# One-hot tables of a graph network made in batches of four by tensor-tensor comparisons

## What was changed

Groups come in batches of four. One tensor-tensor comparison makes `f_hot_key` for four groups, and one makes `f_hot_lo`. The ramp `iota` holds each number four times in a row, and the keys are spread over the width with a stride of zero, so in the table the batch is the innermost dimension; a matmul reads its own group with a step of four elements, for `f_hot_lo` in the weight load and for `f_hot_key` in the moving operand. Two batches are held where four groups were. The tables of a gathered tile become one tensor-scalar comparison for the first chunk (128 wide) and five tensor-tensor comparisons for the other 18 (64 wide each), read with a step of four in the matmuls. Besides, `gamma` and `beta` and the constant `ones` move to memory that is given back after the first part; the parameters come in two DMAs, and one copy fills `places`.

```diff
-HOTS = 4
+HB = 4
+RING = 2
...
-        self.iota = mem.sb("iota", [P, KW], F16)
+        self.iota = mem.sb("iota", [P, KW, HB], F16)
-        self.chunk_dst = mem.sb("chunk_dst", [P, CC * GP])
+        self.chunk_dst = mem.sb("chunk_dst", [P, CC * GP], F16)
...
+def ring(g):
+    return g // HB % RING
...
+HOT_BATCH = [(0, 1)] + [(j, min(j + HB, CH)) for j in range(1, CH, HB)]
+HOT_OF = [b for b, (start, end) in enumerate(HOT_BATCH) for _ in range(start, end)]
+HB_N = len(HOT_BATCH)
...
-        self.hot_key = sb("f_hot_key", [P, HOTS, KW], F16)
-        self.hot_lo = sb("f_hot_lo", [P, HOTS, P], F16)
+        self.hot_key = sb("f_hot_key", [P, RING, KW, HB], F16)
+        self.hot_lo = sb("f_hot_lo", [P, RING, P, HB], F16)
-        self.hot_dst = sb("f_hot_dst", [P, sum(CHUNK_WIDTH)], F16)
+        self.hot_first = sb("f_hot_first", [P, P], F16)
+        self.hot_dst = sb("f_hot_dst", [P, HB_N - 1, P // 2, HB], F16)
...
         def count(strip, g):
-            pe.wait_ge(self.hot_done, 2 * n + 2)
+            if g % HB == 0:
+                pe.wait_ge(self.hot_done, strip.s * (2 * SG // HB) + 2 * (g // HB) + 2)
             nc.tensor.matmul(self.ps_build[:, g // 2 % 2, (g % 2) * KW:(g % 2 + 1) * KW],
-                             self.hot_lo[:, g % HOTS, :], self.hot_key[:, g % HOTS, :],
+                             self.hot_lo[:, r, :, g % HB], self.hot_key[:, r, :, g % HB],
...
         def add_chunk(strip, j):
-            pe.wait_ge(self.dst_hot, m + 1)
+            pe.wait_ge(self.dst_hot, tiles * HB_N + HOT_OF[j] + 1)
+            hot_t = self.hot_first[:] if j == 0 else self.hot_dst[:, HOT_OF[j] - 1, :, (j - 1) % HB]
...
-                        self.hot_dst[:, HOT_COL[j]:HOT_COL[j] + CHUNK_WIDTH[j]],
-                        start=(j == 0 and part == 0), stop=(j == CH - 1 and part == 1))
+                        hot_t, start=(j == 0 and part == 0), stop=(j == CH - 1 and part == 1))
...
         def hot(strip, g):
+            if g % HB:
+                return
-            wait(dve, self.counted, n - HOTS + 1)
-            nc.vector.tensor_scalar(self.hot_key[:, g % HOTS, :], sh.iota[:, 0:KW], sh.key_t[:, bass.ds(n, 1)], None,
-                                    ALU.is_equal).then_inc(self.hot_done, 1)
-            nc.vector.tensor_scalar(self.hot_lo[:, g % HOTS, :], sh.iota[:, 0:P], sh.lo_t[:, bass.ds(n, 1)], None,
-                                    ALU.is_equal).then_inc(self.hot_done, 1)
+            wait(dve, self.counted, n - (RING - 1) * HB)
+            for hot_t, column, width in ((self.hot_key, sh.key_t, KW), (self.hot_lo, sh.lo_t, P)):
+                nc.vector.tensor_tensor(hot_t[:, r], sh.iota[:, 0:width, :],
+                                        column[:, bass.ds(n, HB)].unsqueeze(1).to_broadcast([P, width, HB]),
+                                        ALU.is_equal).then_inc(self.hot_done, 1)
...
         def hot_chunk(strip, j):
-            wait(dve, self.chunk_done, m - CH + 1)
-            nc.vector.tensor_scalar(self.hot_dst[:, HOT_COL[j]:HOT_COL[j] + CHUNK_WIDTH[j]], sh.iota[:, 0:CHUNK_WIDTH[j]],
-                                    sh.chunk_dst[:, bass.ds((strip.s - 1) * CH + j, 1)], None,
-                                    ALU.is_equal).then_inc(self.dst_hot, 1)
+            if j == 0:
+                wait(dve, self.chunk_done, (tiles - 1) * CH + 1)
+                nc.vector.tensor_scalar(self.hot_first[:], self.places[:], sh.chunk_dst[:, bass.ds(col, 1)], None,
+                                        ALU.is_equal).then_inc(self.dst_hot, 1)
+            elif (j - 1) % HB == 0:
+                start, end = HOT_BATCH[HOT_OF[j]]
+                n = end - start
+                wait(dve, self.chunk_done, (tiles - 1) * CH + end)
+                nc.vector.tensor_tensor(self.hot_dst[:, HOT_OF[j] - 1, :, 0:n], sh.iota[:, 0:P // 2, 0:n],
+                                        sh.chunk_dst[:, bass.ds(col, n)].unsqueeze(1).to_broadcast([P, P // 2, n]),
+                                        ALU.is_equal).then_inc(self.dst_hot, 1)
```

More of the change, by code:

```diff
@@ L76, in __init__ @@
         self.ident16 = mem.sb("ident16", [P, P], F16)
-        self.ones = mem.sb("ones", [P, P])
         self.eps = mem.sb("eps", [P, 1])
-        self.iota = mem.sb("iota", [P, KW], F16)
-        self.vec = mem.sb("vec", [P, 6, D])
+        self.iota = mem.sb("iota", [P, KW, HB], F16)
+        self.vec = mem.sb("vec", [P, 4, D])
         self.key_t = mem.sb("key_t", [P, GW * GP], F16)
@@ L113, in __init__ @@
         sb, sem, ps = part.sb, part.sem, part.ps
+        shared.ones = sb("p_ones", [P, P])
         self.unscale = sb("p_unscale", [P, LAYERS])
@@ L116, in __init__ @@
         self.bound = sb("p_bound", [P, LAYERS])
+        self.affine = sb("p_affine", [P, 2, D])
         self.vec_abs = sb("p_vec_abs", [P, 6 * D])
@@ L191, in magnitudes @@
                                 0x7FFFFFFF, None, ALU.bitwise_and).then_inc(self.abs_done, 1)
-        self.link(dve, nc.vector.tensor_scalar(
-            self.vec_abs[:].bitcast(I32), vec[:].rearrange("p v d -> p (v d)").bitcast(I32), 0x7FFFFFFF, None,
-            ALU.bitwise_and))
+        for first, part in ((0, vec), (4 * D, self.affine)):
+            flat = part[:].rearrange("p v d -> p (v d)")
+            self.link(dve, nc.vector.tensor_scalar(
+                self.vec_abs[:, first:first + flat.shape[1]].bitcast(I32), flat.bitcast(I32), 0x7FFFFFFF, None,
+                ALU.bitwise_and))
         self.link(dve, nc.vector.tensor_reduce(self.vec_max[:], self.vec_abs[:].rearrange("p (v d) -> p v d", v=6),
@@ L230, in scales @@
         link(nc.vector.tensor_tensor(self.c_root[:], self.c_root[:], self.w_unscale[:], ALU.mult))
-        for row, factor in ((1, self.after[:, 1:2]), (2, self.after[:, 2:3]), (4, self.scale[:, 0:1]),
-                            (5, self.scale[:, 0:1])):
+        for row, factor in ((1, self.after[:, 1:2]), (2, self.after[:, 2:3])):
             link(nc.vector.tensor_scalar(vec[:, row, :], vec[:, row, :], factor, None, ALU.mult))
+        for row in range(2):
+            link(nc.vector.tensor_scalar(self.affine[:, row, :], self.affine[:, row, :], self.scale[:, 0:1], None,
+                                         ALU.mult))
     def split_weights(self, dve):
@@ L283, in pieces @@
     def pieces(self, dve, it):
-        nc, vec, xn = self.nc, self.sh.vec, self.x_norm[it % 2]
+        nc, affine, xn = self.nc, self.affine, self.x_norm[it % 2]
         hi, lo = (self.hp[:, 0, it * PT:(it + 1) * PT, part, :] for part in range(2))
@@ L288, in pieces @@
         dve.wait_ge(self.x_normed, it + 1)
-        self.link(dve, nc.vector.tensor_tensor(xn, xn, vec[:, 4:5, :].to_broadcast([P, PT, D]), ALU.mult))
-        self.link(dve, nc.vector.tensor_tensor(xn, xn, vec[:, 5:6, :].to_broadcast([P, PT, D]), ALU.add))
+        self.link(dve, nc.vector.tensor_tensor(xn, xn, affine[:, 0:1, :].to_broadcast([P, PT, D]), ALU.mult))
+        self.link(dve, nc.vector.tensor_tensor(xn, xn, affine[:, 1:2, :].to_broadcast([P, PT, D]), ALU.add))
         self.link(dve, nc.vector.tensor_scalar_max(hi, xn, 0.0))
@@ L368, in _ @@
             sp.dma_start(sh.vec[:].rearrange("p v d -> p (v d)"),
-                         vectors.rearrange("p v d -> p (v d)")).then_inc(params_in, 16)
+                         vectors[:, 0:4, :].rearrange("p v d -> p (v d)")).then_inc(params_in, 16)
+            sp.dma_start(feat.affine[:].rearrange("p v d -> p (v d)"),
+                         vectors[:, 4:6, :].rearrange("p v d -> p (v d)")).then_inc(params_in, 16)
             for it in range(BATCHES):
@@ L384, in _ @@
             nc.gpsimd.memset(sh.ident[:], 0.0).then_inc(made, 1)
-            nc.gpsimd.iota(sh.iota[:], pattern=[[1, KW]], base=0, channel_multiplier=0,
+            nc.gpsimd.iota(sh.iota[:], pattern=[[1, KW], [0, HB]], base=0, channel_multiplier=0,
                            allow_small_or_imprecise_dtypes=True).then_inc(made, 1)
@@ L475, in _ @@
             nc.vector.tensor_copy(row_i[:], row_f[:]).then_inc(rows_ready, 1)
-            dve.wait_ge(params_in, 16)
+            dve.wait_ge(params_in, 32)
             feat.magnitudes(dve)
@@ L897 @@
 CHUNKS_END, GATHER_OUT_AT = NT - 8, NT - 7
-HOT_COL = [sum(CHUNK_WIDTH[:j]) for j in range(CH)]
+HOT_BATCH = [(0, 1)] + [(j, min(j + HB, CH)) for j in range(1, CH, HB)]
+HOT_OF = [b for b, (start, end) in enumerate(HOT_BATCH) for _ in range(start, end)]
+HB_N = len(HOT_BATCH)
 LEAD = 6
@@ L934, in __init__ @@
         self.msg = sb("f_msg", [P, CH, 2 * D], F16)
-        self.hot_dst = sb("f_hot_dst", [P, sum(CHUNK_WIDTH)], F16)
+        self.hot_first = sb("f_hot_first", [P, P], F16)
+        self.hot_dst = sb("f_hot_dst", [P, HB_N - 1, P // 2, HB], F16)
         self.idx = sb("f_idx", [P, 2, CH], I32)
+        self.places = sb("f_places", [P, P], F16)
         self.pace = sb("f_pace", [P, 2])
@@ L1001, in count @@
             n = strip.s * SG + g
+            r = ring(g)
             if g % 2 == 0:
```

(34 more changed lines are left out.)

## What the kernel has to compute

```python
def sage(x, src, dst, Wl, bl, Wr):
    agg = segment_sum(x[src], dst)            # sum over the edges of each node
    deg = segment_sum(ones, dst)
    return (agg / max(deg, 1)) @ Wl.T + bl + x @ Wr.T

h = relu(layernorm(x) * gamma + beta)
x = layernorm(x + sage(h, src, dst, W_l, b_l, W_r))            # layer 0
h = relu(sage(x, ..., W1l, b1l, W1r))                          # layer 1
h = relu(sage(h, ..., W2l, b2l, W2r))                          # layer 2
out = layernorm(x + sage(h, ..., W3l, b3l, W3r))               # layer 3
```

## Where the time went without the edit

| what | value |
|---|---|
| median of 3 runs | 2314.66 us (2311.8 to 2317.34) |
| the profiled execution's span | 2313.4 us |
| mean granted clock of TensorE | 0.945 of full speed |
| busy TensorE / its weight loads | 2049.6 us (89%) / 1804.4 us (78%) |
| busy VectorE | 1246.9 us (54%) |
| busy ScalarE / GpSimd | 553.2 us (24%) / 1280.4 us (55%) |
| matmuls of the count groups | from 191.8 to 850.6 us |

### One profiled run, no edit

The page is one execution under the profiler, slowest core; times in us unless marked ns, Lnnn a source line. Parts: engine busy times, 40 slices in busy tenths (PEclk is TensorE's granted clock), DMA queues, the critical chain, the costliest instruction groups (busy, mean ns, idle before and its releaser), DMA issues. The chain is left out here.

```text
span 2313.4 us, 66193 instructions
## 1 busy us (share of the span) xinstructions
PE 2049.6 (89%) x22544; PEld 1804.4 (78%) x22544; DVE 1246.9 (54%) x5030; ACT 553.2 (24%) x1138; POOL 1280.4 (55%) x1579
## 2 busy tenths in 40 slices
PE   1006998898889897999999999999999999999998
PEld 1003887777778776999999998999999989999997
DVE  6886998798889873333333332333333334444444
ACT  4124554454445441111111111111111111111111
POOL 3303354454445432776666637766666377666663
PEclk8556999999999997999999999999999999999999
DMA  3514545455454465666666656666666566666664
GB/s 130 169 64 110 189 160 179 158 167 185 143 205 152 142 235 196 213 226 215 213 213 213 211 177 234 226 220 217 218 221 219 186 234 238 229 225 226 227 227 138
DMA packets 140907, 448.33 MB, mean 194 GB/s; under 512 B 34880, under 2 KB 91328, under 8 KB 131760
## 3 DMA queue, kind: packets, MB, share of 16 engines
q1 hardware_dynamic: 81088, 283.70, 32.0%
q0 software_dynamic: 59632, 162.22, 23.8%
HBM read 350.56 MB, written 95.25 MB: 193 GB/s over the span
## 5 line engine op out<-in xcount | busy, mean ns | idle before, releaser
L1180 POOL DMA_INDIRECT f_msg<-h_dram,f_idx x1216 | 1163.1, 956 | 336.6 <-issue 305.0
L1087 PE MATMUL f_ps_agg<-f_a,hp 128*128 128x256 f16 (+1 forms) x8232 | 1072.4, 273 | 7.1 <-issue 3.3
L1087 PEld LDWEIGHTS f_ps_agg<-f_a,hp 128*128 128x128 f16 x8232 | 742.8, 99 | 78.6 <-issue 7.6
L1087 PE MATMUL f_ps_build<-f_a,hp 128*128 128x256 f16 (+1 forms) x5096 | 602.6, 269 | 0.0
L1087 PEld LDWEIGHTS f_ps_build<-f_a,hp 128*128 128x128 f16 x5096 | 454.1, 98 | 43.5
L1237 DVE SCALAR_TENSOR_TENSOR f_y<-f_ps_proj,f_c_sum,vec 128x256 f32<-128x256 f32 x196 | 94.5, 482 | 512.8 <-PE f_ps_proj L1036 512.2
L1052 PE MATMUL f_ps_gather<-f_hot_dst,f_msg 128*128 128x64 f16 (+1 forms) x4864 | 350.6, 195 | 21.5 <-DMA f_msg<-h_dram,f_idx 11.6
L1118 ACT ACTIVATE f_a<-f_ps_build 128x392 f16<-128x392 f32 x544 | 270.6, 497 | 365.0 <-PE f_ps_build L1005 353.0
L1052 PEld LDWEIGHTS f_ps_gather<-f_hot_dst,f_msg 128*128 128x128 f16 x4864 | 299.8, 99 | 48.6 <-issue 16.1
L1208 DVE TENSOR_SCALAR f_hot_key<-iota,key_t 128x196 f16<-128x196 f16 x1088 | 300.6, 277 | 53.1 <-PE f_ps_build L1005 35.3
L1210 DVE TENSOR_SCALAR f_hot_lo<-iota,lo_t 128x128 f16<-128x128 f16 x1088 | 291.3, 268 | 1.2 <-issue 1.1
(11 more groups left out here) (127 smaller groups left out, 1011.9 us busy)
## 6 DMA issues: line engine op xcount, KB each, us to landing
f_a<-f_a_dram SPq DMA_DIRECT2D x51, 3136.0 KB
f_a_dram<-f_a SPq DMA_DIRECT2D x17, 3136.0 KB, 10.8
f_msg<-h_dram,f_idx POOLq DMA_INDIRECT x1216
h_dram<-hp SPq DMA_DIRECT2D x147, 128.0 KB
hp<-in_x_dram SPq DMA_DIRECT2D x7, 896.0 KB, 5.5
h_dram<-hp SPq DMA_DIRECT2D x7, 896.0 KB
f_res<-in_x_dram SPq DMA_DIRECT2D x49, 128.0 KB
f_x_dram<-f_res SPq DMA_DIRECT2D x49, 128.0 KB
```

Source lines behind the costliest of these rows:

```text
L1087: last = nc.tensor.matmul(self.ps_sums(strip)[:, k, 0:width], self.hp[:, layer % 2, h, part, k * P:(k + 1) * P], self.a_sb[:, b, h, 0:widt ...
L1180: pool.indirect_dma_start(out=self.msg[:, j, :], out_offset=None, in_=self.h_dram[strip.layer], in_offset=bass.IndirectOffsetOnAxis(ap=sel ...
```

## Forecast, written ahead of the run

The prediction took TensorE to bound the later layers and, once VectorE's work shrank, layer 0 too. From 2314.7 us it took off 82 for layer 0 and 8 for strip 0: 2224 us, range 2198 to 2265.

## Timing with the edit

New time over old: 1.066, so slower.

The changed kernel takes 2468.44 us (2465.47 to 2469.3, 4 runs) against 2314.29 us before (4 runs; the median in the first table is that of three of them): a ratio of 1.066, 95% interval 1.065 to 1.068. It is 154 us slower.

What follows compares the result with a forecast made beforehand.

Steps and rivals of the forecast that it cites:

- The matmuls keep their rate: Layer 0's count building: TensorE, at the later layers' 88.7 ns a matmul, would take 508 us and set the pace.
- the strongest way to the other side: Gather matmuls, 350.6 us in all, take half again as long from the four-element step: 175 us more, about 2400; slower 0.09.
- Of up to 97 us in layer 0, 82 are won: Layer 0, 246 to 851 us: 605 us could fall to 508; part stays in waits at batch boundaries and for evictions.
- Comparisons of 970 and 690 ns: VectorE's batched comparisons of 784 and 512 elements, at 1.03 ns per element and about 160 ns fixed: 26.5 us for 16 batches.
- Strip 0, built alone, falls from 34.9 to 26.5 us: First strip's VectorE work, still above ScalarE's 15.9 us: 8 us more to be won.
- The 10 us more: Strip 0: at twice the float32 rate for 16-bit tensor-tensor operations, some 10 us more won; not in the sum.

## Afterwards

### Why the prediction was wrong

The prediction was 2224 us, faster with a chance of 0.88; the measured time was 2468.4 us, 154 us slower than before. The outcome is made of two parts: the batches gained about 50 us, and a new cost of about 204 us was laid on TensorE. The main cause is that the new tables have the four groups of a batch innermost, so that TensorE reads its moving operand with a step of four float16 elements, 8 bytes, and each column then costs about twice as much: a 196-column matmul went from 248 to 337 ns, 0.45 ns more for each column; in the kernel before, 196 columns against 64 made a difference of 54 ns (a median of 248 and a mean of 194), 0.41 ns a column. With contiguous elements read from all three tables (other columns of the same tables, so not the reference's counts) and nothing else altered but a memset the kernel took 2264.8 us, so the step of four costs 203.6 us, more than the whole loss. A complete kernel that has pairs of groups innermost, so that TensorE reads its own columns with a step of two elements, took 2265.7 us.

**The matmuls keep their rate: this is the step that failed.** The prediction said that TensorE binds the later layers and sets the pace in layer 0 once VectorE's work shrinks. That was right, and it turned against the change. Layers 1 to 3 were bound by TensorE before, with 2300 matmuls in 200 us. They read 64-column tables with the new step, and it came down to 2100. The prediction's sum took over the rate of the matmuls from the kernel before and put the cost of their new step at nothing; it was 203.6 us. The mechanism was seen, as the strongest way to the other side, but slower got only 0.09, without a row that bore on it: no matmul of the kernel before read a table with a step. That rival also counted only the gather matmuls, at 175 us. They cost 134 us (what came back when only their tables were read contiguously), and the count matmuls, left out of it, cost 77 us by the same test.

**Of up to 97 us in layer 0, 82 are won: over-sized.** With the operands' steps out of the way the batches, strip 0 included, were worth 51.6 us (2316.5 to 2264.8), and 46.3 us in the complete kernel with pairs innermost (2312.1 to 2265.7), each against the kernel before as measured beside it. The prediction took the pace of the later layers, 88.7 ns a matmul, as the floor for layer 0. With pairs innermost the building of the counts still had one matmul per 97.9 ns (5677 from 246 to 802 us), against 105.6 ns before the change. Wider matmuls are not the reason: counted over the trace of the kernel before, the mean width is 204 columns in both stages. Part of the distance lies in lulls: of the 12 waits of TensorE at the start of a pass through the strip loop, six fall into this stage, which is under a third of the span. These are TensorE's waits in the kernel before, from 192 to 860 us (total us, times, longest), and then with pairs innermost, from 192 to 810 us:

```profile
PE f_ps_build L1005 <- DVE f_hot_lo L1210: 25.8, 41, 4.0
PE f_ps_build L1005 <- DVE f_hot_key L1208: 18.9, 6, 17.9
PE f_ps_root L1070 <- issue: 13.3, 6, 2.4
```

```profile
PE f_ps_build L1029 <- DVE f_hot_lo L1236: 31.3, 23, 19.3
PE f_ps_root L1094 <- issue: 19.9, 6, 3.8
```

The waits for tables, less the first one of each, fell from 26.8 us (25.8 + 18.9 - 17.9) to 12.0 us (31.3 - 19.3), 15 us. No run splits up the rest of the gain; short waits that the matmuls' overlapping durations hide are one candidate, and the mean granted clock from 246 us to the end of the building, 0.96 before and 0.98 with pairs, is another. The six waits at the start of a pass, which no table ends (`f_ps_root <- issue`), rose from 13.3 to 19.9 us. Around such a wait the granted clock falls; three stretches of 4 us with pairs innermost (window, length, busy us and count of TensorE, its weight loads, VectorE, ScalarE and GpSimd, granted clock, DMA share, GB/s):

```profile
500.00:504.00 4.00, 1.30 (x10) 0.96 (x11) 1.75 (x5) 1.17 (x2) 0.00 (x0) 0.83 1.08 438
504.00:508.00 4.00, 4.00 (x37) 3.31 (x36) 0.93 (x3) 1.48 (x3) 0.00 (x0) 0.74 1.12 418
508.00:512.00 4.00, 4.00 (x47) 3.65 (x45) 1.56 (x4) 1.54 (x4) 0.39 (x2) 1.00 0.33 115
```

From 500 to 504 us TensorE issues 10 matmuls, then 37 at a mean clock of 0.74, then 47 at the full 2.4 GHz. The kernel before has such lulls too, six in the window above. In the one at 520 us TensorE also waits 3.2 us for tables, and it issues 11, 9 and 25 matmuls in three stretches of 4 us at clocks of 0.91, 0.50 and 0.50 (0.50 is the lower level, 1.2 GHz). What the lulls cost in all was not measured by a run.

**Comparisons of 970 and 690 ns, which bring VectorE's work in a strip from 32.8 to some 24 us: two errors that hid each other.** The prices were taken from two float32 tensor-tensor operations, at 1.03 ns an element. The comparisons as changed took 567 and 418 ns: 149 ns for 272 elements more, 0.55 ns an element, so the float16 operation runs at about twice that rate. The Trainium skill, page "VectorE: DVE Perf Modes", section "The perf-mode tier table (the rule you actually need)", lists 16-bit tensor-tensor operations at twice the rate of float32 ones, and the trace agrees. But the saving was taken as the difference of durations, 64 x (277 + 268) ns = 34.9 us of old work, which is more than the 32.8 us that VectorE was busy in a whole strip; that could have been seen. The durations of short comparisons overlap: while strip 0 is built, each lasts 0.24 to 0.26 us but starts 0.16 to 0.18 us after the one ahead of it, and four groups cost 1.38 us, not 2.18. A complete kernel with each group's table contiguous, where the key repeats along VectorE's innermost dimension, had just the prices of the prediction, 968 and 683 ns. Four groups cost it 1.49 us, and it took 2338.5 us, 26 us more than the kernel before, so at those prices there was nothing to win. The gain of the batches rests on the doubled rate.

**Strip 0, built alone, falls from 34.9 to 26.5 us: over-sized, in the same way.** From its first count matmul to the first matmul that reads the finished strip, it took 22.8 us in the kernel before (191.8 to 214.6), 18.2 us in the changed kernel (192.5 to 210.7) and 18.0 us with pairs innermost (193.1 to 211.1): under 5 us less, not 8. The 10 us more that were worked out from the Trainium skill's rate did not come. With pairs innermost four groups took 1.10 us, and in that time VectorE waited 0.20 us for a count matmul, TensorE 0.20 us for ScalarE's eviction and ScalarE 0.21 us for a count matmul. So VectorE no longer set the pace there; evictions and count matmuls did, each waiting for the other, at 17.6 us for 16 batches and not at the 15.9 us of the evictions alone.

**What the prediction put at nothing besides.** It had no term for the added copy, the second parameter DMA and the larger ramp, and little was to be seen of them: the first count matmul started at 192.5 us in place of 191.8.

### What to carry to other kernels

A layout has two readers. When a table is laid out for the engine that writes it, look at the step with which TensorE then reads it, and measure one matmul of that form before it is spread over an engine that is already full; here a step of four float16 elements about doubled the time of a column and a step of two was free, so pairs innermost served both sides: 2265.7 us in place of 2468.4. And what an operation costs an engine is the time from one start to the next in a stretch where it runs back to back: durations of short operations overlap, and a sum of them that exceeds the busy time says so.

### What the runs showed of the hardware

- TensorE's moving operand in float16: a step of 1 or 2 elements gives a median of 248 and 250 ns for 196 columns, a step of 4 gives 337 ns. With 64 columns the means are 194, 193 and 235 ns, and the kernel's time says 29 ns a matmul. At the lower clock level (1.2 GHz) the step of 4 cost nothing that can be seen: from 195 to 208 us, at a granted clock of 0.50, the 196-column matmuls lasted 350 to 355 ns with it, and 344 to 367 ns with a step of 2; TensorE was not the limit there, so the time of the kernel doesn't test it. Other steps and other types were not run, so whether the bytes or the elements count is open.
- The weights with a step of 4 load in 113 ns, with a step of 1 or 2 in 98 ns; no loss of time could be pinned on it.
- VectorE's comparison of two float16 tensors takes 562 to 567 ns for 784 elements where the innermost run has two or four different elements, and 968 ns where one operand repeats along it with a step of zero (418 and 683 ns for 512 elements). Between the two sizes that is 0.53 to 0.55 and 1.05 ns an element; the latter is close to the 1.03 ns of the two float32 operations. The Trainium skill, page "VectorE: DVE Perf Modes", section "Mode 2×_1P — pack two bf16 into one 32-bit read", asks for a step of one in 16-bit operands; the runs agree.
- Batched 256-element comparisons took a mean of 318 ns with four groups innermost, 352 ns with two, and 421 ns with each group contiguous.
- Short float16 comparisons of VectorE with one tensor (128 and 196 elements) last 0.24 and 0.26 us and start 0.16 to 0.18 us apart when they run back to back.
- GpSimd's indirect DMA instruction went from a mean of 956 ns to 972 in the changed kernel and 1016 with contiguous groups, where VectorE's two-input operations take longest. No run isolates what makes it longer.
